# A graph layer: single rows in every three groups, a batch norm from parts, and x added by TensorE

### Which function is being tuned?

```python
all_h = jnp.einsum('ni,rio->nro', h, weight)      # h is x: (3125, 256), weight: (8, 256, 256)
msg = all_h[src, rel]                             # 50,000 edges
agg = jax.ops.segment_sum(msg, dst, num_segments=h.shape[0])
mean = jnp.mean(agg, axis=0)
var = jnp.mean(jnp.square(agg - mean), axis=0)
out = (agg - mean) * jax.lax.rsqrt(var + BN_EPS) * gamma + beta
x = _layernorm(x + out, axis=-1)
```

### Which lines change?

Single rows come in every three phases, seven chunks in all; SyncE fetches 96 rows of each and ScalarE 32, in blocks of 4 behind its staging. SyncE starts the first 96 ahead of the load of x. The first chunk's indices are loaded by themselves. The fold of the ring's margin moves from behind the last chunk to the tenth chunk of the rest. The batch norm's statistics of all tiles but the last are put together before the last arrives (`bn_before`), so that each half's last aggregation takes two parts and one tile. In the row stage x of 20 tiles is put into PSUM by TensorE, two tiles to a bank with one product of 512 columns, four banks ahead of the affine pieces, and 5 tiles are added on VectorE. The pieces of the affine step and the normalised tiles are shared out anew.

```diff
-PERIOD = 4
+PERIOD = 3
-SP_ROWS, ROW_LOAD = 128, 16
+SP_ROWS, ROW_LOAD = 96, 16
+ACT_ROWS, ACT_BLOCK = P - SP_ROWS, 4
...
-SETS = [(0, 5), (5, 10), (10, 15), (15, 19), (19, 22), (22, TILES)]
-ACT_PIECES = [[(0, 4)], [(0, 1), (1, 3), (3, 6), (6, 10), (10, 15)]]
-POOL_PIECES = [[(4, 10), (10, 15), (15, 20), (20, TILES)], [(15, 20), (20, TILES)]]
-PE_ADDS = (1, 3, 6, 8, 13, 14, 18, 20, 23)
-POOL_NORMS, DVE_NORMS = (12, 16, 17, 19, 21), (23, 24)
+SETS = [(0, 5), (5, 10), (10, 15), (15, 18), (18, 22), (22, TILES)]
+ACT_PIECES = [[(0, 5)], [(0, 1), (1, 3), (3, 6)]]
+POOL_PIECES = [[(5, 10), (10, 15), (15, 20), (20, TILES)], [(6, 10), (10, 15), (15, 20), (20, TILES)]]
+POOL_ORDER = [(0, 0), (0, 1), (1, 0), (1, 1), (0, 2), (1, 2), (0, 3), (1, 3)]
+ROW_BANKS = [("turned", 0, (0, 1)), ("turned", 1, (3, 4)), ("sums", 3, (5, 6)), ("sums", 0, (8, 9)),
+             ("sums", 1, (10, 11)), ("sums", 2, (13, 14)), ("proj", 0, (15, 16)),
+             ("turned", 0, (18, 19)), ("turned", 1, (20, 21)), ("sums", 3, (23,)), ("sums", 0, (24,))]
+EARLY_BANKS, AHEAD_BANKS = 2, 4
+DVE_ADDS = tuple(t for t in range(TILES) if all(t not in tiles for _, _, tiles in ROW_BANKS))
+POOL_NORMS, DVE_NORMS = DVE_ADDS, (24,)
+HALF_LEAD = 5
...
-                sp.dma_start(staged[:, 0, :], src[0:PART * P].rearrange("(k e) -> e k", e=P)).then_inc(first_staged, 16)
+                sp.dma_start(staged[:, 0, 0:1], src[0:P].rearrange("(k e) -> e k", e=P)).then_inc(chunk_0_staged, 16)
+                sp.dma_start(staged[:, 0, 1:PART],
+                             src[P:PART * P].rearrange("(k e) -> e k", e=P)).then_inc(first_staged, 16)
...
-            sp.wait_ge(gathered[PHASE - 1], 16)
-            sp.wait_ge(padded, 2)
-            sp.dma_start(z[:, 0:TILES - 1, :], x[0:full, :].rearrange("(t p) f -> p t f", p=P)).then_inc(x_in, 16)
...
             with sp.If(bad < 1):
-                with sp.Fori(0, PERIODS) as j:
-
-                    sp.wait_ge(multiplied, (j * PERIOD + 1) * PHASE)
+                def fetch_chunk(j):
                     for first in range(0, SP_ROWS, ROW_LOAD):
                         fetch_rows(sp, mybir.EngineType.SP, j, first, ROW_LOAD, sp_fetched)
+
+                fetch_chunk(0)
+                load_x()
+                with sp.Fori(1, PERIODS) as j:
+
+                    sp.wait_ge(multiplied, (j * PERIOD + 1) * PHASE)
+                    fetch_chunk(j)
...
                     for h in range(PARTS):
                         stage_next(i, h)
+                        if j is not None and first + h * ACT_BLOCK < ACT_ROWS:
+
+                            fetch_rows(act, mybir.EngineType.Activation, j, SP_ROWS + first + h * ACT_BLOCK, ACT_BLOCK, act_fetched)
...
-            def batch_norm(h):
+            def batch_norm(h, measured):
 
                 dve.wait_ge(tail, bn_step(h, 1))
-                dve.bn_aggr(bn[:, h, :], stats[:, h, PAD_TILES:, :].rearrange("p t s -> p (t s)")).then_inc(tail, 1)
+                dve.bn_aggr(bn[:, h, :], measured).then_inc(tail, 1)
...
+                    if k == LAST_AT - 1:
+                        fold_margin(PHASES, c + 1)
+
                 for o in range(HALVES):
-                    for slot in (TILES, TILES + 1):
...
+                    dve.wait_ge(agg_copied[o], TILES + 1)
+                    measure(o, TILES, TILES * P, P).then_inc(before_measured, 1)
+                for o in range(HALVES):
+                    dve.wait_ge(before_measured, o + 1)
+                    dve.bn_aggr(bn_before[:, o, :], stats[:, o, PAD_TILES:TILES + 1, :].rearrange("p t s -> p (t s)")
+                                ).then_inc(before_aggregated, 1)
...
+                for o in range(HALVES):
+                    dve.wait_ge(agg_copied[o], TILES + 2)
+                    dve.bn_stats(bn_parts[:, o, 3 * BN_PIECES:], agg_t[:, o, (TILES + 1) * P:(TILES + 2) * P]
+                                 ).then_inc(tail, 1)
                     if o == 0:
-                        batch_norm(0)
+                        dve.wait_ge(before_packed, BN_PIECES + 2)
+                    batch_norm(o, bn_parts[:, o, :])
+                make_rows()
...
+            def load_rows(b):
+
+                tiles = ROW_BANKS[b][2]
+                pe.matmul(bank_of(b)[:, 0:len(tiles) * DIM], ident[:, :],
+                          z[:, tiles[0]:tiles[-1] + 1, :].rearrange("p t f -> p (t f)"), start=True, stop=False)
+
+            def turn_half(t, h):
+
+                if t not in DVE_ADDS and h == 0 and row_bank(t) >= AHEAD_BANKS and t == ROW_BANKS[row_bank(t)][2][0]:
...
+                    load_rows(row_bank(t))
+                pe.wait_ge(*affine_done(h, t))
+                part = agg_t[:, h, NODE_0 + t * P:NODE_0 + (t + 1) * P]
+                to = row_slot(t)[:, h * P:(h + 1) * P]
+                if t in DVE_ADDS:
+                    return pe.transpose(to, part, ident[:, :])
+                return pe.matmul(to, part, ident[:, :], start=False, stop=(h == HALVES - 1 and t + 1 == bank_done(t)))
...
+                for t in range(TILES):
+                    if t in DVE_ADDS:
+                        if t != DVE_ADDS[0]:
+                            pe.wait_ge(z_ready, DVE_ADDS.index(t))
+                        turn_half(t, 0)
+                    turn_half(t, 1).then_inc(row_ready, 1)
+                    if t + HALF_LEAD < TILES and t + HALF_LEAD not in DVE_ADDS:
+                        turn_half(t + HALF_LEAD, 0)
...
+                    if k < EARLY_BANKS:
+                        pe.wait_ge(x_in, 32)
+                        load_rows(k)
...
+                for b in range(EARLY_BANKS, AHEAD_BANKS):
+                    load_rows(b)
```

More of the change, by code:

```diff
@@ L65 @@
 BN_STEPS = 4
+BN_PIECES = 2
 GROUP = 5
 GROUPS = TILES // GROUP
-SETS = [(0, 5), (5, 10), (10, 15), (15, 19), (19, 22), (22, TILES)]
-ACT_PIECES = [[(0, 4)], [(0, 1), (1, 3), (3, 6), (6, 10), (10, 15)]]
-ACT_EARLY = 4
-POOL_PIECES = [[(4, 10), (10, 15), (15, 20), (20, TILES)], [(15, 20), (20, TILES)]]
-PE_ADDS = (1, 3, 6, 8, 13, 14, 18, 20, 23)
-POOL_NORMS, DVE_NORMS = (12, 16, 17, 19, 21), (23, 24)
-ROW_SLOTS = 4
+SETS = [(0, 5), (5, 10), (10, 15), (15, 18), (18, 22), (22, TILES)]
[9 more added lines that the diff above has]
+HALF_LEAD = 5
 def build(nc, x, src, dst, rel, weight, gamma, beta, out):
@@ L119, in build @@
         bn = sb("bn", [P, HALVES, 2])
+        bn_before = sb("bn_before", [P, HALVES, 2])
+        bn_parts = sb("bn_parts", [P, HALVES, 3 * BN_PIECES + 6])
         bn_sd = sb("bn_sd", [P, HALVES])
@@ L156, in build @@
         part_started = sem("part_started")
+        chunk_0_staged = sem("chunk_0_staged")
         first_staged = sem("first_staged")
         single_in = sem("single_in")
-        sp_fetched = sem("sp_fetched")
+        sp_fetched, act_fetched = sem("sp_fetched"), sem("act_fetched")
         stage_loaded = [sem(f"stage_loaded{h}") for h in range(PARTS)]
@@ L180, in build @@
         g_projected, g_agg = sem("g_projected"), sem("g_agg")
+        before_measured, before_aggregated = sem("before_measured"), sem("before_aggregated")
+        before_packed = sem("before_packed")
         tail = sem("tail")
@@ L218, in fetch_rows, with row_bank, bank_of, bank_done @@
                 eng.dma_start(single_rows[first + e:first + e + 1, :], x[bass.ds(sources[e], 1), :]).then_inc(done, 16)
-        dve_adds = [t for t in range(TILES) if t not in PE_ADDS]
-        def row_slot(t):
[L224 to L227, removed]
+        def row_bank(t):
+            return next(b for b, (_, _, tiles) in enumerate(ROW_BANKS) if t in tiles)
+        def bank_of(b):
+            name, n, _ = ROW_BANKS[b]
+            return {"turned": turned, "sums": sums, "proj": proj}[name][:, n, :]
+        def row_slot(t):
+            if t in DVE_ADDS:
+                return proj[:, 1, 0:DIM]
+            b = row_bank(t)
+            at = ROW_BANKS[b][2].index(t) * DIM
+            return bank_of(b)[:, at:at + DIM]
+        def bank_done(t):
+            return t + 1 if t in DVE_ADDS else ROW_BANKS[row_bank(t)][2][-1] + 1
         def bn_step(h, n):
@@ L274, in _, with load_x @@
             full = (TILES - 1) * P
-            sp.wait_ge(gathered[PHASE - 1], 16)
-            sp.wait_ge(padded, 2)
-            sp.dma_start(z[:, 0:TILES - 1, :], x[0:full, :].rearrange("(t p) f -> p t f", p=P)).then_inc(x_in, 16)
-            sp.dma_start(z[0:LAST_NODES, TILES - 1, :], x[full:NODES, :]).then_inc(x_in, 16)
+            def load_x():
+                sp.wait_ge(padded, 2)
+                sp.dma_start(z[:, 0:TILES - 1, :], x[0:full, :].rearrange("(t p) f -> p t f", p=P)).then_inc(x_in, 16)
+                sp.dma_start(z[0:LAST_NODES, TILES - 1, :], x[full:NODES, :]).then_inc(x_in, 16)
             sp.wait_ge(single_in, 16)
@@ L283, in _ @@
             with sp.If(bad < 1):
-                with sp.Fori(0, PERIODS) as j:
-                    sp.wait_ge(multiplied, (j * PERIOD + 1) * PHASE)
+                def fetch_chunk(j):
```

(154 more changed lines are left out.)

### What did one profiled run look like?

The page is one execution under the profiler, slowest core; times in us unless marked ns, Lnnn a source line. Parts: engine busy times, 40 slices in busy tenths (PEclk is TensorE's granted clock), DMA queues, the critical chain, the costliest instruction groups (busy, mean ns, idle before and its releaser), DMA issues.

```text
span 531.1 us, 13605 instructions
## 1 busy us (share of the span) xinstructions
PE 439.2 (83%) x3338; PEld 410.9 (77%) x3338; DVE 307.7 (58%) x1009; ACT 100.3 (19%) x210; POOL 376.1 (71%) x405
## 2 busy tenths in 40 slices
PE   2888985498888988988988988988988988899873
PEld 1887985498888887977877977977887977789762
DVE  7564663267665655655655555565655555455476
ACT  6021110111222012012022022022022022020155
POOL 6777777577777777777777777777777777777222
PEclk9999888699899989889999989899989999999988
DMA  8494333233333333333333333333333333333006
GB/s 246 121 313 140 109 111 104 83 108 108 105 110 103 111 104 108 109 104 109 104 109 108 104 111 103 108 107 105 111 102 108 106 103 109 102 108 105 14 16 227
DMA packets 30623, 60.77 MB, mean 114 GB/s; under 512 B 8117, under 2 KB 18246, under 8 KB 30582
## 3 DMA queue, kind: packets, MB, share of 16 engines
q0 software_dynamic: 18528, 50.57, 32.7%
q1 hardware_dynamic: 11640, 9.56, 5.8%
q10 hardware_dynamic: 414, 0.20, 0.1%
HBM read 57.10 MB, written 3.20 MB: 114 GB/s over the span
## 4 chain that ended last, share of the span: by engine, by line
PE 48%; issue 12%; POOL 12%; SPq 10%; DVE 8%; DVEq 5%; DMA 2%; ACT 1%; POOLq 0%; ACTq 0%
PE sums L790 26%; PE proj L755 22%; POOL rows L313 12%; SPq L218 7%; DVEq L599 3%; DVE ring L577 2%; SPq L214 2%; DVE ring L588 1%; DMA rows<-in_x,staged 1%; DVE ring L590 1%; DVE select L571 1%; SPq L278 1%; DVE ln_stats L689 1%; DVEq L588 1%; ACT z L479 1%
## 5 line engine op out<-in xcount | busy, mean ns | idle before, releaser
L313 POOL DMA_INDIRECT rows<-in_x,staged x386 | 367.0, 951 | 122.7 <-issue 112.8
L790 PE MATMUL sums<-select,rows 128*128 128x128 f32 x1544 | 260.4, 295 | 57.9 <-DVE select L571 33.7
L790 PEld LDWEIGHTS sums<-select,rows 128*128 128x128 f32 x1544 | 214.2, 202 | 82.2 <-DVE select L571 38.5
L577 DVE TENSOR_TENSOR ring<-ring,sums 128x256 f32 x391 | 164.8, 421 | 158.2 <-PE sums L790 153.7
L755 PE MATMUL proj<-ring,w_sb 128*128 128x128 f32 x1664 | 253.7, 284 | 0.7 <-DVE ring L590 0.7
L755 PEld LDWEIGHTS proj<-ring,w_sb 128*128 128x128 f32 x1664 | 225.0, 201 | 0.9 <-DVE ring L590 0.9
L571 DVE TENSOR_SCALAR select<-lattice,key 128x128 f32<-128x128 f32 x391 | 117.5, 301 | 9.2 <-DVE ring L590 5.8
L388 ACT ACTIVATE staged<-source 128x4 int32 (+1 forms) x97 | 19.7, 205 | 342.3 <-PE sums L790 342.2
L435 ACT ACTIVATE ring<-zeros 128x2048 f32 x23 | 43.9, 1911 | 0.0
L588 DVE TENSOR_TENSOR ring<-ring (+1 forms) x24 | 10.3, 428 | 39.4 <-issue 39.4
L391 ACT ACTIVATE agg_t<-proj 128x128 f32 (+1 forms) x52 | 14.4, 277 | 67.9 <-PE proj L755 67.9
(11 more groups left out here) (80 smaller groups left out, 72.5 us busy)
## 6 DMA issues: line engine op xcount, KB each, us to landing
single_rows<-in_x SPq DMA_DIRECT2D x640, 1.0 KB
rows<-in_x,staged POOLq DMA_INDIRECT x386, 2.8
z<-in_x SPq DMA_DIRECT2D x1, 3072.0 KB
w_sb<-in_L_gnn_weight SPq DMA_DIRECT2D x1, 2048.0 KB
out<-z SPq DMA_DIRECT2D x3, 640.0 KB
out<-z SPq DMA_DIRECT2D x1, 512.0 KB
out<-z SPq DMA_DIRECT2D x1, 384.0 KB
out<-z SPq DMA_DIRECT2D x1, 256.0 KB
```

The costliest lines, as they stand in the source:

```text
L313: pool.indirect_dma_start(out=rows[0:edges, slot, :], out_offset=None, in_=x[:, :], in_offset=bass.IndirectOffsetOnAxis(ap=indices, axis=0 ...
L577: dve.tensor_tensor(ring[:, :, :, bass.ds(at, WINDOW)], ring[:, :, :, bass.ds(at, WINDOW)], sums[:, k % SUM_SLOTS, 0:DIM].rearrange("p (h ...
L790: last = pe.matmul(sums[:, k % SUM_SLOTS, half], rows[:, k, half] if period is None else single_rows[:, half], select[:, k % SEL_SLOTS, :, ...
```

### How long did it take before?

| what | value |
|---|---|
| time, median of 3 runs | 532.94 us (532.45 to 533.86) |
| the profiled execution | 533.82 us, span 531.1 us |
| busy: TensorE / VectorE / ScalarE / GpSimd | 439.2 / 307.7 / 100.3 / 376.1 us |
| gathers (line 313) | 386, 951 ns each; the first starts at 4.11 us, the last at 490.61 us |
| check of the indices (line 538) | 10.9 us |
| first 128 single rows on SyncE (lines 214, 218) | 33.56 us until the landing at 99.18 us |
| last projection (line 755) | 495.40 to 502.81 us |
| second half's batch norm done (line 560) | 505.88 us |
| first and last layer norm statistics (line 689) | 508.69 and 525.41 us |
| first and last store issued (lines 293, 298) | 516.33 and 528.54 us |

### What happened to the run time?

Change in run time: -1.5%.

The changed kernel takes 525.6 us (525.3 to 525.86), the kernel before 533.4 us in the same measurement: a ratio of 0.9847, 95% interval 0.9823 to 0.987. The profiled execution took 525.3 us, its span is 523.5 us against 531.1 before.

The account below looks back on a forecast made before the run. GpSimd's unbroken issue of gathers, one every 1.25 us, was taken to bound the kernel up to about 491 us. 532.9 less 5.8 for the loop and 5 for the tail gave 522 us, range 517 to 529.

Parts of the forecast that it names:

- 5.8 us from the loop: Loop: ends 5.8 us earlier, from two gathers left out (2.5), the stop avoided (3.0) and the split first load (0.3).
- 5 from the tail: Whole tail: 5 us less, from the fold, the second aggregation, VectorE's fewer additions and stores that start earlier.
- a stop of 3.0 us: Loop at 98 us: the gathers' stop of 3.30 us instead of 0.30 goes as TensorE's wait shrinks, 3.0 us.
- two gathers: Loop: single rows in every third group make seven chunks of five, so two gathers go, 2.5 us.
- GpSimd's issue bounds the loop: Loop up to about 491 us: GpSimd issues one gather every 1.25 us without a break, TensorE some 3 us behind.
- The first fetch ahead of x: Loop: first fetch starts by 20 us, rows land by about 68; TensorE's 12.6 us wait shrinks to a few us.
- the first gather: Start of the loop: the split of the first load gives 0.3 us.
- The fear that ScalarE's fetches would slow SyncE's: Rival, loop: shared feed, up to 0.8 us a row, 96 rows 77 us, end near 600 us; 0.08 for slower.
- taking the fold of the ring's margin off the path: Tail: the fold (0.42 us) and its clearing leave the path, 0.8 us together.
- the batch norm: Tail: the second aggregation shrinks from 0.83 us to about 0.2.
- VectorE's saving of 3.5 us: Tail, row stage: VectorE loses 11 of 16 additions, 0.32 us apart, 3.5 us, and this mostly survives.
- TensorE's 15.3 us: Tail: TensorE's x and halves take 15.3 us behind four banks filled ahead, against about 17 us of tail before.

### Why was the prediction right in the loop and wrong in the tail?

The prediction was 522 us, with 5.8 us from the loop and 5 from the tail. The kernel takes 525.6 us, before 533.4. In the profiled executions the last gather goes out 7.24 us earlier, and what follows it is 0.36 us shorter. That the time came within 4 us of the forecast is in part luck: the loop's error, 1.4 us too little, offsets some of the tail's, 4.6 us too much.

- **Main cause: GpSimd issues its gathers without a break, one every 1.25 us, so the time falls by what is taken out of that sequence: a stop of 3.0 us, and two gathers.** That GpSimd's issue bounds the loop was right. With the loop's part of the change alone the kernel takes 526.16 us against 533.4, so 7.2 of the 7.8 us are the loop's. With single rows every four phases again, 386 gathers and not 384, the changed kernel takes 528.15 us: two gathers are worth 2.55 us, where 2.5 were expected. The Trainium skill, page "Perfetto Trace Analysis", section "DMA Optimizations", says that where the generation of descriptors is the bottleneck, balancing DMAs across the engines that can issue them (sync, scalar, GpSimd) may help. The 2.55 us, for two chunks moved from GpSimd to SyncE and ScalarE, agree.
- **The first fetch ahead of x.** That the wait of 12.6 us for single rows had stopped GpSimd, and that an earlier fetch would end this, was right: TensorE finds the rows at 66 us without waiting for them, and the stop of 3.0 us is gone. With x loaded first again, and all else as changed, TensorE waits 16.0 us, GpSimd stops for 7.06 and 1.49 us more than usual, and the kernel takes 533.7 us, the time before the change. So the closer spacing of the single rows pays only together with the earlier fetch. The earlier fetch pays without the closer spacing: with single rows every four phases the last gather still goes out 4.61 us earlier than before.
- **The loop's size was set too low**, 5.8 us for 7.24: the first gather came 0.74 us earlier, not 0.3, and 1.0 us lay in pieces that the sum had left out, mostly single gathers that took 1.1 to 1.3 us before and not the usual 0.95. Such gathers turn up again in other runs with the new loop, so this part is not shown to be the change's.
- **The fear that ScalarE's fetches would slow SyncE's** did not come true: 96 rows took SyncE 46.8 us, 0.49 us each, where 128 rows had taken 63.4 us, 0.50 each.
- **Wrong: taking the fold of the ring's margin off the path would give 0.8 us.** The 0.72 us in which TensorE waited for the fold is gone, but TensorE now waits 0.84 us for the last gather's rows, and from the issue of the last gather to the copy of the last projected half it takes 12.56 us instead of 12.23. In all runs with the new tail the loop's last product starts 3.5 to 4.1 us after that gather's issue, in the two with the old tail (the kernel before, and the loop's part of the change alone) 2.75 to 2.78. Why the rows come later there is open.
- **Right, but half of what came: the batch norm.** The forecast was that the second half's aggregation would shrink from 0.83 to 0.2 us; it takes 0.21. The path from the copy of the last projected half to `bn_shift`, the batch norm's last value, is 1.10 us shorter. The other 0.48 us lie in one VectorE instruction, `bn_scale`, 0.64 us before and 0.16 now. Before, GpSimd was still applying the first half's batch norm until 505.50 us, and this instruction ended at 505.51; now GpSimd has two of those pieces to do there, not four, and is done 1.1 us ahead of it. No run took this apart.
- **Wrong, the step that cost most: VectorE's saving of 3.5 us "mostly survives".** VectorE lost 11 of its 16 additions of x to TensorE, and the row stage was to become shorter by nearly as much. From `bn_shift` to the last `ln_shift`, the value that the last of six sets of tiles needs before it is normalised, it takes 20.99 us, before 21.14. TensorE's 15.3 us had been summed well: TensorE is done 15.45 us after `bn_shift` starts, before 17.88. But that sum was held against the whole stage, and the stage has two stretches with two other limits. Over the first three sets TensorE now sets the pace, and slower than VectorE did: a set of five tiles takes it 4 x 0.45 (the halves of four tiles) + 2 x 0.86 (the x of two tiles at a time) + 0.22 (the tile whose x VectorE adds) = 3.74 us by the trace, the sets come 3.72 us apart, and with VectorE's additions they had come 3.30 to 3.42 apart. In the last three sets, where TensorE is nearly done, VectorE waits for ScalarE, whose square root for a set stands behind the normalisations of the set before: 2.7 us in two waits, before 0.4. With the x of the last 12 tiles that TensorE adds left out, the kernel takes 523.22 us and the sets come 2.75 us apart; with two square roots moved between the normalisations it takes 524.46 us; with both 522.39 us, and the stretch is 16.80 us. So both limits are shown, at 2.36 and 1.81 us of the stretch. The Trainium skill, page "PSUM — Partial Sum Buffer", section "Engine vs sequencer instructions", says that ScalarE's queue is strictly first in, first out. The trace agrees: the last set was aggregated at 516.88 us, its square root started at 518.03.
- **Not counted: the end.** From the last `ln_shift` to the end of the span it takes 4.91 us, before 4.35. The last store is issued 1.85 us behind that `ln_shift`, before 1.79, so nearly all of the half microsecond lies behind the last store's issue. Why is open.

### What carries over to other kernels?

Where one engine issues without a break, count its instructions and its stops: they are the time, and a wait elsewhere cost here only what it stopped of that issue (12.6 us of waiting cost 3.0 us, 16.0 us cost 8.6). When work moves from one engine to another, compare both by the piece that the pipeline hands on (here a set of five tiles, 3.72 us against 3.30 to 3.42), not by the totals. Behind the stretch that an engine had bounded, look at the order of the queues: a short instruction that the next step waits for should not stand behind longer ones whose results are needed later.

### What did the runs show of the hardware that I had not expected?

Rows fetched by ScalarE at the same time did not slow SyncE's: 0.49 us a row on SyncE with ScalarE fetching a quarter of the rows, 0.50 without. VectorE's `bn_scale` of 128 values took 0.64 us where GpSimd was at work on the batch norm beside it and 0.16 where not; with the old tail behind the new loop it was 0.63 us, and again it ended with GpSimd's work (498.65 and 498.64 us). TensorE's granted clock in the first 7 us of the row stage was 0.76 in the kernel before, where TensorE had waited 2.9 us ahead of it, so that part of it ran at the lower level (1.2 GHz), and 1.00, the full 2.4 GHz, in the changed kernel, where it filled banks with x in that gap. With the old tail behind the new loop it was 0.76 again, after the same wait of 2.9 us. That goes with the 2.1 us by which the first set is ready sooner; no run took it apart from the banks filled ahead.
